# Two scratch tensors of a MetaFormer block get new layouts: v by channel chunk, position, image, and y by block of 8 channels, image

**Profiler page.** One profiled execution on the slowest core, in us unless ns is written; L12 is line 12 of the kernel. 1 busy time (PEld: TensorE's weight loads), 2 busy tenths in 40 slices (PEclk: granted clock), 3 DMA queues, 4 the chain that ended last, 5 costly groups with the idle time before them and its releaser, 6 DMA issues.

```text
span 3118.3 us, 50606 instructions
## 1 busy us (share of the span) xinstructions
PE 2862.5 (92%) x17050; PEld 2435.9 (78%) x17050; DVE 1948.0 (62%) x3798; ACT 999.0 (32%) x1901; POOL 346.6 (11%) x303
## 2 busy tenths in 40 slices
PE   8999989999677777879999999999999999999998
PEld 6777877777566666767888888888888888888888
DVE  3466555565565656666666677666666776666674
ACT  5233333333111121232333333334333333333333
POOL 2021011010100000001111111111111111111110
PEclk9999999999888888989999999999999999999997
DMA  3344554655899999861212212211122212211220
GB/s 128 147 159 169 178 185 172 195 186 184 167 221 216 211 211 219 210 218 61 68 68 99 76 67 75 86 67 67 67 78 94 71 67 91 71 67 67 67 68 21
DMA packets 294996, 385.07 MB, mean 123 GB/s; under 512 B 21357, under 2 KB 191085, under 8 KB 294134
## 3 DMA queue, kind: packets, MB, share of 16 engines
q1 hardware_dynamic: 254774, 287.79, 33.5%
q10 hardware_dynamic: 40128, 96.02, 8.8%
HBM read 221.20 MB, written 162.53 MB: 123 GB/s over the span
## 4 chain that ended last, share of the span: by engine, by line
PE 40%; DVE 11%; issue 3%; POOL 1%; ACT 1%; DMA 1%; DVEq 0%; ACTq 0%; POOLq 0%
PE work L980 20%; PE acc L980 11%; PE ffn L980 9%; DVE zh L1217 3%; DVE u L1214 2%; DVE s L1163 2%; DVE r L1159 2%; POOL s L949 1%; DVE zl L1219 1%; ACT u L1101 1%; PE ffn L1005 0%; DMA x<-w_scratch 0%; DVE r L1165 0%; DMA x<-in_L_conv_Wo 0%; DMA x<-in_fc_wT 0%
## 5 line engine op out<-in xcount | busy, mean ns | idle before, releaser
L737 DVE STREAM_TRANSPOSE T<-A 128x672 f32<-128x672 f32 x448 | 346.9, 842 | 207.7 <-DMA A<-rel_kernel 194.1
L1101 ACT ACTIVATE u<-work,bu 128x512 f32<-128x512 f32 (+1 forms) x200 | 136.1, 681 | 842.3 <-PE work L980 839.9
L1249 DVE TENSOR_TENSOR hl<-hf,hh 128x256 fp32r<-128x256 f32 (+1 forms) x400 | 168.2, 421 | 326.1 <-ACT hh L1121 326.1
L980 PE MATMUL work<-xth,wu_hi 128*128 128x512 f32 (+1 forms) x800 | 314.0, 393 | 13.1 <-DVE xtl L1146 13.1
L980 PE MATMUL acc<-wo_hi,zh 128*128 128x512 f32 x784 | 314.3, 401 | 10.4 <-DVE zl L1219 10.4
L571 PE MATMUL psVA<-wv_hi,xthA 128*128 128x512 f32 x784 | 321.7, 410 | 0.0
L571 PE MATMUL psVA<-wv_lo,xthA 128*128 128x512 f32 x784 | 313.3, 400 | 0.0
L980 PE MATMUL work<-xtl,wu_hi 128*128 128x512 f32 (+1 forms) x800 | 313.1, 391 | 0.0
L980 PE MATMUL work<-xth,wu_lo 128*128 128x512 f32 (+1 forms) x800 | 313.1, 391 | 0.0
L571 PE MATMUL psVA<-wv_hi,xtlA 128*128 128x512 f32 x784 | 312.8, 399 | 0.0
L980 PE MATMUL acc<-wo_hi,zl 128*128 128x512 f32 x784 | 310.0, 395 | 0.0
(11 more groups left out here) (133 smaller groups left out, 5704.7 us busy)
## 6 DMA issues: line engine op xcount, KB each, us to landing
v_scratch<-vA ACTq DMA_DIRECT2D x98, 512.0 KB, 2.6
y_scratch<-yB SPq DMA_DIRECT2D x128, 392.0 KB, 6.9
y<-y_scratch SPq DMA_DIRECT2D x192, 256.0 KB, 5.0
xA<-in_x SPq DMA_DIRECT2D x98, 256.0 KB, 2.7
xt_scratch<-xtA ACTq DMA_DIRECT2D x98, 256.0 KB, 2.0
xt<-xt_scratch SPq DMA_DIRECT2D x24, 1024.0 KB, 7.0
x<-in_x SPq DMA_DIRECT2D x24, 1024.0 KB, 4.9
out<-r SPq DMA_DIRECT2D x24, 1024.0 KB, 5.0
```

Of the source, the lines that this page charges most:

```text
L737: tr = nc.vector.transpose(turned[:, :, jj], windows)
L980: mm = nc.tensor.matmul(out, a[p], b[q], start=(first and i == 0), stop=(last and i == 2))
L1101: nc.scalar.activation(u[:, m % 2, 0:n], work[m % 2][:, 0:n], ACT.Silu, bias=bu[:, m:m + 1]).then_inc(u_ready, 1)
L1249: nc.vector.tensor_tensor(hl[:, m % HR, 0:pairs], hf[:, m % 2, 0:pairs], hh[:, m % HR, 0:pairs].bitcast(F32), ALU.subtract).then_inc(hl_re ...
```

**Timings so far.**

| | us |
|---|---|
| median of 3 runs | 3117.34 (3115.7 to 3123.27) |
| profiled execution, its time | 3120.13 |
| profiled execution, its span | 3118.3 |
| TensorE busy | 2862.5 (92%) |
| VectorE busy | 1948.0 (62%) |
| ScalarE busy | 999.0 (32%) |
| GpSimd busy | 346.6 (11%) |

**Reference program.**

```python
xf = layernorm(x)                                  # over the 512 channels
u  = silu(xf @ Wu + bu)                            # 1024 channels
v  = silu(xf @ Wv + bv)                            # 1024 channels
a  = relative_position_mlp(27*27 offsets)          # one value per offset and channel
t  = a * 0.999 ** dist                             # placed in a 28x28 array
y  = irfft2(rfft2(v, (28, 28)) * rfft2(t, (28, 28)))[:14, :14]   # per channel, per image
x  = x + (u * y @ Wo + bo)
t  = tokens(x); h = layernorm(t)
# Haar transform over 2x2 blocks (token pairs, channel pairs); only ll goes through the MLP
ll_new = gelu(interp(ll) @ fc1.T + b1) @ fc2.T + b2
out = t + inverse_haar(ll_new, lh, hl, hh)
```

**Change tried.** v in DRAM was [token, channel]; it becomes [chunk of 128 channels, position, image, channel]. The store of a tile of v is split into four, so that each part lies in one image, and its destination has runs of 128 channels; the load of v becomes one contiguous run per position. y in DRAM was [channel, token]; it becomes [block of 8 channels, image, channel, position]. Its store writes all 8 channels and 196 positions of an image as one run, in one DMA instead of two; its load is split into four parts per tile, so that each part lies in one image. The store of the transposed x moves from ScalarE's queue to SyncE's, three tiles behind the load of x; ScalarE's loop in `values` and SyncE's in `groups` are unrolled. The waits follow the new counts.

```diff
--- before.py
+++ after.py
@@ -52,6 +52,7 @@
 A_ROW = 768
 CC = 16
 CHUNKS = D // CC
+YC = CC // 2
 VC = P
 V_PIECES = 6
 FIRST_PIECES = (0, 20, 40, 58, IMAGES)
@@ -377,6 +378,7 @@
         psV = [[ctx.enter_context(nc.psum_tensor(f"psVA{i}{n}", [P, 512], F32)) for n in range(2)] for i in range(2)]
         b_loaded, const_set = sem("bv_loaded"), sem("constA")
         WU_AFTER = 4
+        XT_LAG = 3
         WU_PARTS = EC
         wu_stage = env.xt.rearrange("p i c -> p (i c)").rearrange("p (k n) -> p k n", n=D)
         wu_staged, wu_hi, wu_lo = sem("wu_staged"), sem("wu_hi_done"), sem("wu_lo_done")
@@ -389,6 +391,20 @@
         PAIRS = TILES // 2
         v_cleared = sem("v_cleared")
         CLEARS = 8
+        STORES = 4
+
+        def rows_of(t):
+
+            j, s = divmod(t, 2)
+            cuts = [0] + [98 * b - P * j for b in range(IMAGES + 1) if 0 < 98 * b - P * j < P] + [P]
+            parts = list(zip(cuts[:-1], cuts[1:]))
+            while len(parts) < STORES:
+                a, b = max(parts, key=lambda q: ((q[1] - q[0]) % 16 > 0 and q[1] - q[0] > 16, q[1] - q[0]))
+                n = b - a
+                cut = a + (n // 16 * 16 if n > 16 and n % 16 else n // 2)
+                parts.remove((a, b))
+                parts += [(a, cut), (cut, b)]
+            return [(a, b, *divmod(2 * P * j + 2 * a + s, POS)) for a, b in sorted(parts)]
 
         def pairs_of(piece):
 
@@ -412,12 +428,18 @@
             def load(j, s, first):
                 sp.wait_ge(normed, 2 * j + s - 1)
                 sp.dma_start(x[s][:], pair_rows(d["x"], j, s)).then_inc(x_loaded[s], 16)
+                if not first:
+                    store_xt(2 * j + s - XT_LAG, (s + XT_LAG) % 2)
+
+            def store_xt(t, s):
+                sp.wait_ge(xt_ready, t + 1)
+                sp.dma_start(env.xt_dram[bass.ds(t, 1)].rearrange("o p c -> (o p) c"), xt[s][:]).then_inc(xt_stored[s], 16)
 
             def first_v(piece):
                 if piece == 0:
                     sp.wait_ge(v_cleared, CLEARS)
                 for s in range(2):
-                    sp.wait_ge(v_stored[s], 16 * pairs_of(piece))
+                    sp.wait_ge(v_stored[s], 16 * STORES * pairs_of(piece))
                 for kh in range(2):
                     load_v(sp, env, 0, 0, kh, *FIRST_PIECES[piece:piece + 2])
 
@@ -441,7 +463,10 @@
 
             sp.wait_ge(env.a_stored, 2 * 16 * DC)
             sp.wait_ge(env.w1_stored, 16 * LC * HID // 512)
-            done = 1
+            for s in range(2):
+                load(1, s, True)
+            store_xt(0, 0)
+            done = 2
             for i in range(2):
                 at = before_pair(i)
                 more_pairs(sp, load, done, at)
@@ -456,7 +481,11 @@
             more_pairs(sp, load, done + 6, before_pair(2))
             first_v(2)
             more_pairs(sp, load, before_pair(2), PAIRS)
+            for t in range(TILES - XT_LAG, TILES):
+                store_xt(t, t % 2)
             first_v(3)
+            for s in range(2):
+                sp.wait_ge(xt_stored[s], 16 * PAIRS)
 
         @block.gpsimd
         def _(pool):
@@ -522,7 +551,7 @@
                 t = 2 * j + s
                 dve.wait_ge(v_prod, t + 1)
                 if not first:
-                    dve.wait_ge(v_stored[s], 16 * j)
+                    dve.wait_ge(v_stored[s], 16 * STORES * j)
                 for n in range(2):
                     c = slice(n * 512, (n + 1) * 512)
                     nc.vector.tensor_tensor(v[s][:, c], psV[s][n][:], bvb[:, c], ALU.add).then_inc(v_pre, 1)
@@ -598,34 +627,28 @@
                     act.wait_ge(v_prod, t - 1)
                 nc.scalar.copy(xth[s][:], psT[s][:]).then_inc(hi_ready, 1)
 
-            def store_xt(j, s):
-                t = 2 * j + s
-                act.wait_ge(xt_ready, t + 1)
-                act.dma_start(env.xt_dram[bass.ds(t, 1)].rearrange("o p c -> (o p) c"), xt[s][:]).then_inc(xt_stored[s], 16)
-
-            def silu(j, s, first):
-                t = 2 * j + s
+            def silu(t):
                 act.wait_ge(v_pre, 2 * (t + 1))
-                nc.scalar.activation(v[s][:], v[s][:], ACT.Silu).then_inc(v_act, 1)
+                nc.scalar.activation(v[t % 2][:], v[t % 2][:], ACT.Silu).then_inc(v_act, 1)
+
+            def store_v(t):
                 act.wait_ge(v_act, t + 1)
-                act.dma_start(pair_rows(env.v_dram, j, s), v[s][:]).then_inc(v_stored[s], 16)
-
+                for a, b, image, pos in rows_of(t):
+                    dst = env.v_dram[:, pos:pos + 2 * (b - a) - 1:2, image, :].rearrange("k q c -> q k c")
+                    act.dma_start(dst, v[t % 2][a:b, :].rearrange("p (k c) -> p k c", c=VC)).then_inc(v_stored[t % 2], 16)
 
             act.wait_ge(const_set, 1)
             nc.scalar.activation(warm[:], minus_half[:], ACT.Silu)
+            for t in range(TILES):
+                high(t // 2, t % 2, t < 2)
+                if t >= 2:
+                    silu(t - 2)
+                    store_v(t - 2)
+            for t in range(TILES - 2, TILES):
+                silu(t)
+                store_v(t)
             for s in range(2):
-                high(0, s, True)
-                store_xt(0, s)
-            with act.Fori(1, PAIRS) as j:
-                for s in range(2):
-                    high(j, s, False)
-                    store_xt(j, s)
-                    silu(j - 1, s, False)
-            for s in range(2):
-                silu(PAIRS - 1, s, False)
-            for s in range(2):
-                act.wait_ge(v_stored[s], 16 * PAIRS)
-                act.wait_ge(xt_stored[s], 16 * PAIRS)
+                act.wait_ge(v_stored[s], 16 * STORES * PAIRS)
 
 
 def load_xt(sp, env, g, nt):
@@ -637,7 +660,7 @@
 
     for p in range(ROWS_HALF):
         row = (kh * ROWS_HALF + p) * SIDE
-        src = env.v_dram.rearrange("(b q) c -> q b c", q=POS)[row:row + SIDE, b0:b1, bass.ds((2 * j + s) * VC, VC)]
+        src = env.v_dram[bass.ds(2 * j + s, 1), row:row + SIDE, b0:b1, :].rearrange("o q b c -> (o q) b c")
         q.dma_start(env.v[s][p * PAD:p * PAD + SIDE, kh, b0:b1, :], src).then_inc(env.v_loaded[s], 16)
 
 
@@ -690,9 +713,8 @@
         @block.sync
         def _(sp):
             def store_y(n, par):
-                for h in range(2):
-                    dst = env.y_dram.rearrange("(n h q) (b p) -> n h b q p", h=2, q=HQ, p=POS)[bass.ds(n, 1), h]
-                    sp.dma_start(dst.rearrange("o b q p -> (o b) q p"), y[par][h * IMAGES:(h + 1) * IMAGES]).then_inc(y_stored[par], 16)
+                dst = env.y_dram.rearrange("(n h) b q p -> n (h b) (q p)", h=2)[bass.ds(n, 1)]
+                sp.dma_start(dst.rearrange("o r f -> (o r) f"), y[par].rearrange("p q n -> p (q n)")).then_inc(y_stored[par], 16)
 
             def chunk(j, s, tt, first, last):
                 n = 2 * TPV * j + TPV * s + tt
@@ -721,7 +743,7 @@
                 sp.wait_ge(y_out, BANKS * (n + 1))
                 store_y(n, n % 2)
             for s in range(2):
-                sp.wait_ge(y_stored[s], 16 * CHUNKS)
+                sp.wait_ge(y_stored[s], 16 * CHUNKS // 2)
 
         @block.vector
         def _(dve):
@@ -782,7 +804,7 @@
                 n = 2 * TPV * j + TPV * s + tt
                 par = tt % 2
                 if not (first and n < 2):
-                    act.wait_ge(y_stored[par], 32 * (TPV * j + TPV // 2 * s + tt // 2))
+                    act.wait_ge(y_stored[par], 16 * (TPV * j + TPV // 2 * s + tt // 2))
                 if not (last and s == 1 and tt >= TPV - 2):
                     act.wait_ge(T_ready, n + 1)
                     load_A(act, env, n + 2, par)
@@ -863,6 +885,7 @@
                 k = slice(i * src.shape[1] // 2, (i + 1) * src.shape[1] // 2)
                 pieces.append((src[:, k, :], hi[:, k, :], lo[:, k, :]))
         WO = 2
+        Y_PARTS = 4
 
         def stage(i):
 
@@ -871,6 +894,17 @@
 
         def tiles(g):
             return max(0, min(GT, TILES - GT * g)) if g >= 0 else 0
+
+        def image_parts(g, nt):
+
+            first, end = g * G, g * G + nt * P
+            cuts = [0] + [POS * b - first for b in range(IMAGES) if first < POS * b < end] + [nt * P]
+            parts = list(zip(cuts[:-1], cuts[1:]))
+            while len(parts) < Y_PARTS:
+                a, b = max(parts, key=lambda q: q[1] - q[0])
+                parts.remove((a, b))
+                parts += [(a, (a + b) // 2), ((a + b) // 2, b)]
+            return sorted(parts)
 
         def halves(g, cur, m):
 
@@ -898,7 +932,11 @@
                 sp.dma_start(in_pairs(x, nt), token_pairs(x_rows, g, nt)).then_inc(x_loaded, 16)
 
             def load_y(g, m, nt):
-                sp.dma_start(y[:, m % YR, 0:nt * P], env.y_dram[m * P:(m + 1) * P, bass.ds(g * G, nt * P)]).then_inc(y_loaded[m % YR], 16)
+                rows = slice(m * P // YC, (m + 1) * P // YC)
+                for a, b in image_parts(g, nt):
+                    image, pos = divmod(g * G + a, POS)
```

(11 more changed lines are left out.)

**After the run.** The kernel now needs 0.8% less time.

| | before | after |
|---|---|---|
| median of 11 runs, us | 3124.61 (3115.7 to 3139.28) | 3100.26 (3089.09 to 3117.62) |
| profiled execution, its time | 3120.13 | 3111.16 |
| profiled execution, its span | 3118.3 | 3109.4 |
| first to last matmul of the convolution | 805.0 to 1349.3 (544 us) | 802.6 to 1342.1 (539 us) |
| from there to the end | 1769 us | 1767 us |

The ratio is 0.992 (95% interval 0.9899 to 0.994): 24 us came where 145 were forecast. The projection and the last stage kept their lengths; the convolution, which was to lose 155 us, is 5 us shorter in the two profiled executions, and the one after is among the slower runs of its kernel.

The account below looks back on a forecast made before the run. The prediction took the convolution to be bound by DMA engines filled with small packets, with VectorE waiting for A. Its sum was 3117 - 155 (convolution) + 10 (late landings, queue bursts) = 2972 us, range 2935 to 3030.

Parts of the forecast that it names:

- Small packets, not bytes, fill the engines: Convolution: DMA engines busy 0.99 of the time at only 213 GB/s, because y moves in 784-byte and v in 512-byte runs.
- The 114 MB need 338 us at 338 GB/s: Convolution: with contiguous transfers, the bytes moved in 536 us at 213 GB/s would need about 338 us, 5.3 us per chunk.
- Three limits of 5.3 to 5.5 us: Convolution, per chunk: DMA 5.3, VectorE 5.4, TensorE 5.5 us; imperfect overlap gives 6.1 us, 390 us in all, saving 155 us.
- The wait that carries it: Convolution: VectorE idles 207.7 us before its transposes, 194.1 of that for the DMA of A.
- The price in the projection: Projection: v written in 512-byte runs costs 89 us more DMA time, share 0.52 to 0.66 of 630 us, off the path.
- The 10 us set aside: Allowance in the sum: late landings and bursts in SyncE's queue may cost 10 us.
- the 3 us per tile: Strongest way to end slower: scattered v stores hold up two v buffers, 98 x 3 = 294 us, giving 3256 us; slower 0.05.
- The last stage, forecast to stay as it was: Last stage: y is read in shorter runs, but only 0.22 of DMA is in use, so no change.
- One sum for both transfers: Convolution: y and v both become contiguous, 6272 bytes and about 10 KB, and share one estimate of 114 MB at 338 GB/s.

**Why the gain fell short.**

The main cause of the measured outcome is this: of the transfers of the convolution, the load of v stayed slow, because each load puts 14 rows into 14 adjacent partitions of SBUF, and that, not the run length alone, set its pace. Long runs raised it only from 10.7 to 13.0 bytes per ns of a packet's time, where the store of y reaches 23. With 14 packets of v in flight, v moved 148 GB/s in runs of 512 bytes and 145 GB/s in the long ones. With the rows sent to partitions 9 apart and nothing else changed, a long packet of v took 541 ns instead of 1071 at that same number in flight, and the changed kernel took 3024.07 us instead of 3100.26, which is 76 of the 128 us that it had stayed above the forecast 2972; cutting the long runs into 2 KB pieces left it at 3102.79 us. The rows then no longer stand where the Toeplitz matrix has them, so that kernel computes something else, and only its time is of use; the same holds for the wide loads of v below.

Point by point:

- Small packets, not bytes, fill the engines. Half right. The change did bring the DMA share in the convolution down, from 0.99 to 0.81, so the short runs had cost time. That this alone sets the stage's pace was wrong: the rate stayed at 214 GB/s. Slow packets of v filled the time as well, and they were taken for short packets. Once the rows were spread, the long runs did pay: the two layouts then stood 83 us apart instead of 24.
- The 114 MB need 338 us at 338 GB/s, 5.3 us per chunk. This is the step that failed: the rate in the sum. The 338 GB/s was scaled up from the projection, and so was measured on transfers that spread over 128 partitions and was carried over to one that reaches 14 at a time. Scaled in the same way, the convolution gave 263 GB/s (218/0.83) after the change, and 339 (258/0.76) with the rows of v spread. The rate was right for a load that the kernel doesn't do.
- Three limits of 5.3 to 5.5 us overlap to 6.1 us per chunk, 390 us, a saving of 155 us. They do overlap that well, 5.9 us, in the last eight chunks, in which no v is read. In the 48 chunks from the eleventh to the 58th, through which v is read, a chunk took 8.8 us both before and after (421 and 423 us in all). The whole convolution took 539 us, 5 less than before.
- The wait that carries it is still VectorE's for A: 194 us before, 172 after. Over the whole stage, a load of A landed 5.4 us after its issue in the median before, 7.0 after, although it didn't change. Its own packets took 141 ns on average before and 144 after, so the added time is not in them; it shares the engines with packets of v of 725 and 1086 ns, and two buffers give it only one chunk of slack. With four buffers for A the kernel took 3066.23 us; with v in wide loads (one transfer of 112 rows for seven of 14, with 14% more bytes), 3053.59; with both, 2986.28. This wait is the second thing that held the gain back.
- The price in the projection, 89 us of DMA time off the path: right. Four stores in 512-byte runs instead of one raised the DMA share from 0.52 to 0.68 (forecast 0.66), and TensorE's busy time in those 630 us stayed (605 and 606 us). The 10 us set aside did not come, nor did the 3 us per tile by which the stores of v might have held up their buffers: the convolution began at 802.6 us instead of 805.0.
- The last stage, forecast to stay as it was: right, 1769 and 1767 us, at a DMA share of 0.26 instead of 0.22.
- One sum for both transfers, by their bytes: the two halves are unlike. With v's new layout alone the kernel took 3099.72 us, the whole gain; with y's alone 3147.98 us, a loss of 0.6%.

The Trainium skill, SBUF — State Buffer, Door 1: The DMA port swizzle, says that "DMA bandwidth depends on how many of the 16 SBUF ports your partitions reach". By its map 14 partitions from a multiple of 16 on reach four ports, and its table has about 109 GB/s as the limit of one transfer to partitions 0 to 15, four ports as well. The trace agrees in direction: 14 packets of 10,240 bytes in flight took about 1000 ns each, 143 GB/s, against 385 ns where few were in flight, and partitions 9 apart, which by the same map reach 14 ports, brought the gain. Seven loads in flight need not stand in the same four ports, which may be why 143 lies above 109; no run here shows it.

What stays open: why y's part alone loses time, why the wide loads help less than the spread ones, what keeps the kernel with both edits at 6.5 us per chunk, and what a spread or padded layout that computes the right convolution would give.

**What to carry to other kernels.**

A GB/s figure belongs to a shape of transfer: before a time is scaled with it, compare how many partitions, and which, each transfer reaches at once, and get the bytes per ns of the very packets that are to get faster. When DMA engines are busy all the time at a low rate, ask of each kind of packet whether it is short or slow; a longer run mends only the first. And a small load with two buffers that shares the engines with a bulk load wants slack of its own: the two edits together gave 114 us where each alone gave 47 and 34.

**What the runs showed of the hardware.**

- With 14 packets of v in flight, each of 10,752 or 11,264 bytes, a packet took 1071 ns when each load put its 14 rows into adjacent partitions, and 541 ns when they went to partitions 9 apart; a 512-byte packet took 48 and 29 ns. With adjacent rows that is 148 GB/s for the short and 145 GB/s for the long packets.
- A packet of 2048 bytes took 84 ns at the median when its transfer spread over 128 partitions and 149 ns when it went to 14.
- Issuing a load whose rows go to partitions 9 apart took 784 ns in SyncE's queue, against 383 ns for 14 adjacent ones (both medians).
- The DMA share says how long packets were in the engines, not how well they moved: 0.99 stood for 213 GB/s and 0.81 for 214.
